# Two-layer decoder: fused add and maximum in the self-attention scores, and moved loads, halvings and normalisations

### What does this kernel compute?

```python
def _layernorm(x, axis=-1, eps=1e-05):
    m = jnp.mean(x, axis=axis, keepdims=True)
    v = jnp.var(x, axis=axis, keepdims=True)
    return (x - m) / jnp.sqrt(v + eps)

# self-attention, 16 heads of 8 (layer 0: causal mask; layer 1: relative bias added to the scores)
att = jnp.einsum('bhqd,bhkd->bhqk', q, k) * (1.0 / np.sqrt(D))
att = jnp.where(causal, att, -jnp.inf)
att = jax.nn.softmax(att, axis=-1)
out = jnp.einsum('bhqk,bhkd->bhqd', att, v)

x = x + L0_attn(layernorm(x));  x = x + L0_xattn(layernorm(x), ctx);  x = x + L0_moe(layernorm(x))
x = x + L1_attn(layernorm(x));  x = x + L1_xattn(layernorm(x), ctx);  x = x + L1_columns(layernorm(x))
```

### Which lines change?

In all pairs of both self-attentions (`FUSED`) the add and the maximum of a chunk become eight instructions, one for each head, that add the bias and give the row's maximum in one pass; `find_max` is empty there, and GpSimd waits for the add instead. Where the middle pair of a step is a self-attention pair, the next pair is normalised at the head of the step and no longer in quarter 1. The first two pairs of the wide attention are normalised on ScalarE, with a scale and a shift that GpSimd finds with two more operations. The first weight matrices are loaded by SyncE's queue behind the identity, and no longer as the first load of ScalarE's. ScalarE's first rounding of the wide weights moves from quarter 3 to quarter 2 of step 0; GpSimd's second subtraction that gives their lower half moves from quarter 2 of step 1 to the end of its quarter 3.

```diff
+    ON_SCALAR = (PAIRS, PAIRS + 1)
+
+    def find_shift(self, pool, slot):
+
+        count = slot - self.ON_SCALAR[0] + 1
+        pool.tensor_tensor(self.minus_mean[:, slot, :], self.zero_col[:, :], self.moments[:, slot, :, 0],
+                           ALU.subtract).then_inc(self.shift_step, 1)
+        pool.wait_ge(self.shift_step, 2 * count - 1)
+        pool.wait_ge(self.rstd_ready, slot + 1)
+        pool.tensor_tensor(self.shift[:, slot, :], self.minus_mean[:, slot, :], self.rstd[:, slot, :],
+                           ALU.mult).then_inc(self.shift_step, 1)
+
+    def normalise_on_scalar(self, act, slot, xn):
+
+        act.wait_ge(self.shift_step, 2 * (slot - self.ON_SCALAR[0] + 1))
+        for u in range(2):
+            last = act.activation(xn[:, u, :], self.x[:, 2 * (slot % PAIRS) + u, :], ACT.Identity,
+                                  bias=self.shift[:, slot, u:u + 1], scale=self.rstd[:, slot, u:u + 1])
+        return last
...
+    LEAST = -3.0e38
+    FUSED = tuple(range(2 * PAIRS))
+
+    def maxima_found(self, n, chunk):
+
+        return 4 * (n - sum(m < n for m in self.FUSED)) + chunk + 1
...
     def subtract_max(self, pool, p, chunk):
         c = (self.base + p) * 4 + chunk
-        wait_for(pool, self.s.max_ready, c + 1)
+        if self.base + p in self.FUSED:
+            wait_for(pool, self.s.biased_ready, c + 1)
+        else:
+            wait_for(pool, self.s.max_ready, self.maxima_found(self.base + p, chunk))
...
-        dve.tensor_tensor(self.buf.scores[:, chunk, :, 0:self.KL], self.banks_of(p, chunk)[:, :, 0:self.KL], bias,
-                          ALU.add).then_inc(self.s.biased_ready, 1)
+        scores, banks = self.buf.scores[:, chunk, :, 0:self.KL], self.banks_of(p, chunk)[:, :, 0:self.KL]
+        if self.base + p in self.FUSED:
+            for h in range(8):
+                last = dve.tensor_tensor_reduce(scores[:, h, :], banks[:, h, :], bias[:, h, :], 1.0, self.LEAST,
+                                                ALU.add, ALU.max, self.buf.row_max[:, chunk, h:h + 1])
+        else:
+            last = dve.tensor_tensor(scores, banks, bias, ALU.add)
+        last.then_inc(self.s.biased_ready, 1)
 
     def find_max(self, dve, p, chunk):
+        if self.base + p in self.FUSED:
+            return
...
+        ahead = middle is not None and middle.own
         if r == 0:
+            if ahead and upcoming:
+                upcoming.normalise(dve, upcoming_pair)
             if lean:
...
             if upcoming:
-                upcoming.normalise(dve, upcoming_pair)
+                if not ahead:
+                    upcoming.normalise(dve, upcoming_pair)
                 yield True
...
         if r == 0 and has(t):
+            if self.phase * PAIRS + t in self.core.ON_SCALAR:
+                wait_for(act, self.xnT_psum, t - 1)
+                self.core.normalise_on_scalar(act, self.phase * PAIRS + t, self.xn[:, t % 2, :, :]).then_inc(
+                    self.xn_ready, 1)
+                yield True
             wait_for(act, self.xnT_psum, t + 1)
...
         if r == 0 and has(t):
-            wait_for(dve, self.xnT_psum, t - 1)
-            self.core.normalise(dve, self.phase * PAIRS + t, self.xn[:, t % 2, :, :]).then_inc(self.xn_ready, 1)
+            if self.phase * PAIRS + t not in self.core.ON_SCALAR:
+                wait_for(dve, self.xnT_psum, t - 1)
+                self.core.normalise(dve, self.phase * PAIRS + t, self.xn[:, t % 2, :, :]).then_inc(self.xn_ready, 1)
             yield True
...
                     core.load_identity(sync, d["identity"])
+                    self0.load_matrices(sync)
                     core.load_pair(sync, d["x"], 1)
...
                         core.find_rstd(pool, step + 1)
+                        if step + 1 in core.ON_SCALAR:
+                            core.find_shift(pool, step + 1)
...
-                    if (step, r) in ((0, 3), (1, 2)):
-                        cross0.split_weights_gpsimd(pool, step)
+                    if (step, r) == (0, 3):
+                        cross0.split_weights_gpsimd(pool, 0)
                     for phase, t in active(step):
                         phase.gpsimd(pool, t, r)
+                    if (step, r) == (1, 3):
+                        cross0.split_weights_gpsimd(pool, 1)
...
-                        self0.load_weights(act)
+                        self0.load_columns(act)
...
-                    if (step, r) in ((0, 3), (1, 2)):
-                        cross0.setup_scalar(act, step)
+                    if (step, r) == (0, 2):
+                        cross0.setup_scalar(act, 0)
+                    if (step, r) == (1, 2):
+                        cross0.setup_scalar(act, 1)
```

More of the change, by code:

```diff
@@ L89, in __init__ @@
         self.rstd = self.sbuf("rstd", [TOK, slots, 2])
+        self.minus_mean, self.shift = self.sbuf("minus_mean", [TOK, slots, 2]), self.sbuf("shift", [TOK, slots, 2])
+        self.zero_col = self.sbuf("zero_col", [TOK, 2])
         self.eps_col, self.minus_half = self.sbuf("eps_col", [TOK, 2]), self.sbuf("minus_half", [TOK, 2])
@@ L95, in __init__ @@
             self.sem(what) for what in ("stats_ready", "moments_ready", "var_ready", "rstd_ready"))
+        self.shift_step = self.sem("shift_step")
     def sem(self, name):
@@ L160, in prepare_gpsimd @@
         pool.memset(self.eps_col[:, :], EPS)
+        pool.memset(self.zero_col[:, :], 0.0)
         pool.memset(self.minus_half[:, :], -0.5).then_inc(self.filled, 1)
@@ L243, in __init__ @@
             core.sem(f"{name}_{what}") for what in ("loaded", "prepared", "projected", "b_out_ready"))
-        self.scaled, self.w_scaled = core.sem(f"{name}_scaled"), core.sem(f"{name}_w_scaled")
+        self.scaled = core.sem(f"{name}_scaled")
+        if scale_q != 1.0:
+            self.w_scaled = core.sem(f"{name}_w_scaled")
         if relative is not None:
@@ L261, in __init__, with load_matrices, load_columns @@
         self.banks_probsT = psum[:, 6:8, :].rearrange("p b c -> p (b c)")
[L265 to L268, removed]
+    def load_matrices(self, eng):
+        loaded = self.core.early_w_loaded if self.base == 0 else self.loaded
+        eng.dma_start(self.w[:, :, :], self.dram["w"]).then_inc(loaded, 16)
+    def load_columns(self, eng):
+        loaded = self.core.early_loaded if self.base == 0 else self.loaded
+        eng.dma_start(self.cols[:, :], self.dram["cols"]).then_inc(loaded, 16)
     def load_mask(self, sync):
@@ L2194, in _ @@
                     sync.wait_ge(cross0.score_psum, 32)
-                    self1.load_weights(sync)
+                    self1.load_matrices(sync)
+                    self1.load_columns(sync)
                     self1.setup_sync(sync)
-                    cross1.load_weights(sync)
+                    cross1.load_matrices(sync)
+                    cross1.load_columns(sync)
                     cross1.setup_sync(sync)
```

### What did one profiled run look like?

How to read it: one execution, slowest core, us unless ns; L and a number is a source line. 1 busy time by engine, 2 the same in 40 slices (tenths; PEclk the granted TensorE clock), 3 DMA queues, 4 the chain that set the end, 5 groups by cost and what they waited for, 6 DMA issues and landing times.

```text
span 424.4 us, 8828 instructions; the slowest of 8 cores (418.9 to 424.4 us)
## 1 busy us (share of the span) xinstructions
PE 371.6 (88%) x3329; PEld 299.4 (71%) x3329; DVE 315.4 (74%) x743; ACT 225.7 (53%) x377; POOL 197.6 (47%) x242
## 2 busy tenths in 40 slices
PE   2769979889999999879999999859988999879784
PEld 1346657678798998779999999726665777556564
DVE  2589977768787866865667675698999888832885
ACT  1458852553644646362122324277888988763431
POOL 4596763312325722230253332476767667641542
PEclk9999996999999999999999999978999999975998
DMA  5600000000640000020078630000000000000001
GB/s 132 185 0 2 2 2 0 2 10 0 156 152 2 0 2 2 2 66 2 19 105 97 94 73 0 3 0 2 8 10 9 10 0 3 2 1 0 2 13 39
DMA packets 13206, 12.83 MB, mean 30 GB/s; under 512 B 4219, under 2 KB 11563, under 8 KB 12780
## 3 DMA queue, kind: packets, MB, share of 16 engines
q1 hardware_dynamic: 12732, 12.00, 13.4%
q10 hardware_dynamic: 432, 0.27, 0.2%
HBM read 9.64 MB, written 2.62 MB: 29 GB/s over the span
## 4 chain that ended last, share of the span: by engine, by line
PE 62%; DVE 19%; issue 9%; ACT 7%; POOL 1%; DMA 1%; POOLq 0%; DVEq 0%; ACTq 0%
PE banks L442 7%; PE banks L1388 6%; PE banks L431 5%; PE banks L458 4%; PE banks L1373 3%; PE banks L1374 3%; PE banks L1375 3%; PE banks L1066 3%; PE banks L1102 3%; PE banks L1077 3%; PE banks L1091 3%; DVE narrow_b_row_max L577 3%; DVE narrow_b_scores L571 2%; PE banks L1043 2%; PE banks L1797 2%
## 5 line engine op out<-in xcount | busy, mean ns | idle before, releaser
L362 POOL TENSOR_TENSOR narrow_b_scores<-narrow_b_scores,narrow_b_row_max 128x1024 f32<-128x1024 f32 (+1 forms) x32 | 49.6, 1561 | 16.9 <-DVE narrow_b_row_max L577 16.9
L1433 ACT ACTIVATE moe_gate<-banks 128x512 f32<-128x512 f32 x32 | 19.2, 599 | 57.0 <-PE banks L1375 57.0
L991 POOL TENSOR_TENSOR cross_probs<-cross_exps,cross_inv_sums 128x616 f32<-128x616 f32 x16 | 19.5, 1219 | 59.2 <-DVE cross_inv_sums L1259 59.2
L442 PE MATMUL banks<-ident,narrow_b_scores 128*128 128x128 f32 (+1 forms) x256 | 37.7, 294 | 5.7 <-ACT narrow_b_scores L495 4.7
L442 PEld LDWEIGHTS banks<-ident,narrow_b_scores 128*128 128x128 f32 (+1 forms) x256 | 30.3, 154 | 16.2 <-ACT narrow_b_scores L495 8.6
L1499 DVE TENSOR_TENSOR moe_hidden<-moe_gate,banks 128x512 f32<-128x512 f32 x32 | 22.0, 687 | 24.5 <-ACT moe_gate L1433 24.2
L501 ACT COPY narrow_b_probsT<-banks 128x1024 f32<-128x1024 f32 (+1 forms) x32 | 32.4, 1014 | 12.7 <-PE banks L442 12.4
L362 POOL TENSOR_TENSOR narrow_a_scores<-narrow_a_scores,narrow_a_row_max 128x1024 f32<-128x1024 f32 x16 | 30.2, 1899 | 15.1 <-DVE narrow_a_row_max L577 15.1
L1388 PE MATMUL banks<-moe_wd,moe_hidden 128*128 128x128 f32 x256 | 34.3, 277 | 0.3 <-DVE moe_weighted L1483 0.3
L495 ACT ACTIVATE narrow_b_scores<-narrow_b_scores 128x1024 f32<-128x1024 f32 (+1 forms) x32 | 28.8, 899 | 7.0 <-POOL narrow_b_scores L362 6.9
L1388 PEld LDWEIGHTS banks<-moe_wd,moe_hidden 128*128 128x128 f32 x256 | 31.2, 191 | 1.7 <-issue 1.6
(11 more groups left out here) (276 smaller groups left out, 1107.7 us busy)
## 6 DMA issues: line engine op xcount, KB each, us to landing
bias_lines<-self_line SPq DMA_DIRECT2D x1, 2048.0 KB, 23.8
moe_gate_raw<-in_moe_gate SPq DMA_DIRECT2D x1, 1024.0 KB, 6.0
moe_up_raw<-in_moe_up SPq DMA_DIRECT2D x1, 1024.0 KB, 9.9
moe_wd<-in_moe_down SPq DMA_DIRECT2D x1, 1024.0 KB, 13.3
self_bias<-bias_lines SPq DMA_DIRECT2D x1, 1024.0 KB, 7.8
x_all<-in_x SPq DMA_DIRECT2D x4, 128.0 KB, 5.3
cross_w_raw<-in_cross_wq SPq DMA_DIRECT2D x1, 512.0 KB, 6.5
cross_w_raw<-in_cross_wv SPq DMA_DIRECT2D x1, 512.0 KB, 12.3
```

The source lines that it names most:

```text
L362: pool.tensor_tensor(scores, scores, self.buf.row_max[:, chunk, :].unsqueeze(2).to_broadcast([TOK, 8, self.KL]), ALU.subtract).then_inc(se ...
L442: last = pe.transpose(self.banks_probsT[0:self.KL, h * TOK:(h + 1) * TOK], self.buf.scores[:, chunk, h, 0:self.KL], self.core.ident[:, :])
L991: pool.tensor_tensor(self.probs[:, r % 2, :, :], self.exps[:, r % 2, :, :], self.inv_sums[:, r % 2, :].unsqueeze(2).to_broadcast([TOK, 8, ...
L1433: act.activation(self.gate[:, e % 2, :, :], self.bank_gate[e % 2].rearrange("p (f t) -> p f t", f=self.F_TILES), ACT.Silu).then_inc(self.g ...
```

### What were the times without the change?

| | |
|---|---|
| time, median of 3 runs | 426.11 us (425.75 to 426.31) |
| time of the profiled execution | 426.16 us, with a span of 424.4 us on the slowest core |
| span of the cores | 418.9 to 424.4 us |
| PE busy (share of the span) | 371.6 us (88%) |
| PEld | 299.4 us (71%) |
| DVE | 315.4 us (74%) |
| ACT | 225.7 us (53%) |
| POOL | 197.6 us (47%) |
| chain that ended last | PE 62%, DVE 19%, issue 9%, ACT 7%, POOL 1%, DMA 1% |

### What did the forecast say?

VectorE, busy 12.86 of 13.00 us, was taken to bound the second self-attention's steps. Savings of some 4, perhaps 1, about 1.8, about 1.5 and 0.7 us were summed to about 9, giving 417 us, between 408 and 428.

### Faster or slower?

New time over old: 0.9856, so faster.

The changed kernel takes 419.9 us (median of 4 runs, 418.63 to 421.19) against 426.14 us: a ratio of 0.9856, with a 95% interval of 0.9821 to 0.9891. The profiled execution has a span of 416.9 us on its slowest core, 412.0 to 416.9 us over the eight.

What follows compares the result with a forecast made beforehand.

Steps and rivals of the forecast that it cites:

- the wide normalisation: First wide normalisation, 2.46 us on VectorE, moves to ScalarE; claimed to give about 1.5 us.
- the moved subtractions: In the first steps, earlier halvings of the wide weights were claimed to give perhaps 0.7 us.
- the fused pieces: Self-attention chunks at 2.16 us, 0.26 less: some 4 us in the second stage, perhaps 1 us in the first.
- the early normalisation: Next pair normalised at the step's head: 0.60 us after a 1.09 us wait, saving about 1.8 us once.
- VectorE's pace sets the second self-attention: Second self-attention: VectorE, busy 12.86 of 13.00 us, bounds the step, so cheaper chunks save 1.0 us a step.
- the wait would eat the gain elsewhere: Normalisation at the head: beyond the one saving of about 1.8 us, waiting for the scale eats most of the gain.
- The later weight load: Loading the first weight matrices later was claimed to give nothing.
- the 1 us that the fused pieces were to give there: First self-attention: less of the cheaper chunks' saving reaches the end, perhaps 1 us.

### Why was the prediction right in its direction and range, and wrong about the cause?

The prediction was 417 us, between 408 and 428; the kernel took 419.9, a fall of 6.2 us where 9 were forecast. The sum came near by luck: two terms that were far too small, the wide normalisation and the moved subtractions, made up for two that did not come, 5 us for the fused pieces and 1.8 for the early normalisation.

**The main cause.** The gain comes from two stalls in the first layer, not from the second self-attention. (1) The step in which the first pair's softmax runs fell from 16.9 to 12.7 us. GpSimd's subtractions that split the wide weights, 2.4 us each, no longer stand ahead of and between its score subtractions. With these moves and the moved loads alone the step took 12.4 us, and the kernel 422.0 us against 424.8 for the kernel before on the same chip. With only the rounding and the subtractions put back the step took 15.4 us; in the whole kernel's time (421.2 us) that is within the noise. (2) The step in which the wide attention starts fell from 26.3 to 20.8 us. There VectorE's normalisation of the wide attention's first pair stood behind a maximum of 1.21 us, met GpSimd's add and subtraction and took 2.46 us. TensorE waited 3.37 us for it, and behind the wait its granted clock, which has the levels 1.2 and 2.4 GHz, was lower: a mean of 0.77 over 15 us on the slowest core, and eight transposes of 128x128 took 1.91 us there where the changed kernel's took 1.04. The timeline of VectorE, GpSimd and TensorE in that step before, the same eight transposes after, and the window before:

```profile
60.88 1.21 DVE L577 TENSOR_REDUCE narrow_a_row_max<-narrow_a_scores 128x8 f32<-128x1024 f32 x1
...
61.80 0.73 POOL L370 TENSOR_TENSOR x_all<-x_all,self_b_out 128x256 f32<-128x256 f32 x1
62.48 1.90 POOL L362 TENSOR_TENSOR narrow_a_scores<-narrow_a_scores,narrow_a_row_max 128x1024 f32<-128x1024 f32 x1
...
64.52 0.69 PE L1012 MATMUL banks<-ident,cross_xn 128*128 128x128 f32 x2 [3.37 <-DVE cross_xn L139]
...
67.34 1.91 PE L442 MATMUL banks<-ident,narrow_a_scores 128*128 128x128 f32 x8
```
```profile
58.06 1.04 PE L481 MATMUL banks<-ident,narrow_a_scores 128*128 128x128 f32 x8
```
```profile
60.00:75.00 15.00, 11.63 (x98) 8.77 (x94) 12.29 (x22) 3.91 (x7) 6.06 (x6) 0.77 0.00 0
```

Either of two parts of the change cures this alone: without the fused pieces, but with ScalarE's normalisation, the step took 21.7 us; with the fused pieces, but the normalisation on VectorE, 21.0; without both, 26.4, with the granted clock at 0.77 again. (The kernel took 420.6, 419.8 and 422.0 us.)

**The step that failed: VectorE's pace sets the second self-attention, so a cheaper chunk makes its steps shorter by 1 us each.** The fused pieces were even cheaper than forecast: a chunk takes 1.7 us from start to start, where 2.16 was forecast and the add and the maximum took 2.26 by the same measure. But the four steps of that stage went from 56.4 to 57.7 us, and with everything but the fusion they took 57.1 and the kernel 420.6. These are windows of one whole step in the kernel before, in the one with everything but the fusion, and in the changed one (us, then busy us and count of TensorE, its weight load, VectorE, ScalarE and GpSimd, the granted clock, DMA share and GB/s):

```profile
303.03:316.09 13.06, 11.56 (x137) 8.18 (x133) 12.93 (x19) 11.49 (x19) 9.09 (x7) 1.00 0.04 8
```
```profile
296.20:309.64 13.44, 11.64 (x133) 8.24 (x134) 12.11 (x20) 11.68 (x19) 9.13 (x7) 1.00 0.03 7
```
```profile
296.32:309.79 13.47, 11.86 (x134) 8.27 (x132) 11.44 (x76) 11.60 (x18) 9.05 (x7) 1.00 0.03 8
```

VectorE's idle time in the step goes from 0.13 to 1.33 and 2.03 us. Of the idle time 1.16 us are the wait for the scale, that is for GpSimd's reciprocal deviation. This wait comes with the normalisation's place at the head of the step, and not with the fusion. In the kernel before two maxima of 2.31 us stood behind the statistics, while GpSimd found the scale, and the normalisation came later, between an add and a maximum. The fused pieces then take some 2.3 us less of VectorE in a step than the adds and maxima did, and lose them again: the normalisation at the head takes 2.52 us where it took 0.92 without them, and VectorE idles 0.7 us more, since it waits for TensorE's next scores (0.60 us in this step, 0.82 in the step before). That TensorE's next scores come late because a fused chunk reads its bank for 1.7 us, where the add read it for 1.2, was not tested apart.

```profile
303.71 2.31 DVE L577 TENSOR_REDUCE narrow_b_row_max<-narrow_b_scores 128x8 f32<-128x1024 f32 x2
```
```profile
292.48 0.29 DVE L613 CUSTOM_DVE_ANT_0 narrow_b_scores<-banks,self_bias 128x128 f32<-128x128 f32 x1 [0.82 <-PE banks L470]
```

The chain that ended last shows the trip to GpSimd and back at the head of a step of the changed kernel (start us, us, what):

```profile
283.10 0.26 DVE moments L127 x2
283.36 0.07 issue
283.43 0.19 POOL var_eps L132
283.70 0.71 POOL rstd L135
284.46 0.05 issue
284.51 0.12 DVE narrow_b_xn L162
284.64 0.46 issue
285.10 1.93 DVE narrow_b_xn L162
```

Busy time went down, but this trip and waits for GpSimd and TensorE came onto the chain.

**The normalisation at the head of the step was priced as 0.60 us and a wait of 1.09, and was to save 1.8 us once, in the first layer.** It waits 1.16 us and then takes 2.52, since GpSimd goes on from the scale straight to an add and a subtraction. Without the fused pieces GpSimd does the add and then waits 1.55 us for a maximum, and the pair takes 0.92 us. VectorE, and GpSimd beside it, in the changed kernel, and VectorE without the fused pieces:

```profile
284.51 2.52 DVE L162 TENSOR_SCALAR narrow_b_xn<-x_all,moments,rstd 128x128 f32<-128x128 f32 x2 [1.16 <-POOL rstd L135]
```
```profile
284.37 0.72 POOL L409 TENSOR_TENSOR x_all<-x_all,self_b_out 128x256 f32<-128x256 f32 x1
285.05 3.75 POOL L401 TENSOR_TENSOR narrow_b_scores<-narrow_b_scores,narrow_b_row_max 128x1024 f32<-128x1024 f32 x2
```
```profile
284.69 0.92 DVE L162 TENSOR_SCALAR narrow_b_xn<-x_all,moments,rstd 128x128 f32<-128x128 f32 x2 [1.16 <-POOL rstd L135]
```

In the changed kernel the pair ends at 287.03 us; GpSimd's first subtraction of 1.90 us ends at 286.95. The 1.8 us did not come either: in the step of the first layer that they were read from, the moves alone, with the normalisation in quarter 1, brought the pair from 3.5 to 0.76 us (medians of the cores), and the head added to them, with no fused pieces, made that step longer (14.0 us against 12.4; that kernel also has ScalarE's two normalisations, which come in later steps). That the wait would eat the gain elsewhere was right, and it ate more: without the fused pieces the four steps of the second self-attention took 57.1 us with the head and 56.4 without. But beside the fused pieces the head is what keeps the change from a loss: with the normalisation back in quarter 1 the four steps took 64.5 us and the kernel 429.4. There GpSimd's subtractions run without a pause, and in two of the steps the pair took 3.27 and 3.93 us.

**The terms that were mis-sized.** The wide normalisation was put at 1.5 us; the step gave 5.5: the sum took only a part of TensorE's wait of 3.37 us and left out the lower clock behind it. As the change stands, though, ScalarE's part in this is 0.2 us, since the fused pieces alone would have done it. The halvings, GpSimd's subtractions for the wide weights and their rounding, were put at 0.7 us; with the moved loads they gave 4.5 in their step alone, and 2.7 came back when they were put back into the changed kernel. The later weight load was put at nothing. VectorE waited only 0.23 us for the weights, but the first statistics, which wait for `x`, came 1.2 us earlier in all kernels with that load moved. Whether the load is the cause was not tested by itself. The fused pieces gave 1.1 us of it back in the first two steps (13.6 us in the kernels with them, 12.5 in those without), where they stand in front of the next statistics. So the first self-attention did not gain the 1 us that the fused pieces were to give there.

The waits of the normalisation for GpSimd agree with the Trainium skill, page "SBUF — State Buffer", section "Who interferes with whom": a VectorE instruction that uses its second pair of ports, as this form may, or that reads two tensors from SBUF, and a GpSimd instruction that reads SBUF exclude one another for the length of the one that started first. In the steps shown the normalisation ended 0.08 us behind the end of a GpSimd operation, and a form of it that reads the reciprocal deviation as a second tensor 0.14 us behind. By the same section an instruction with one input from SBUF and one from PSUM is free of this, and the trace agrees: the fused pieces that lay wholly within a GpSimd subtraction took 285 ns on the mean, and those clear of all of them 287.

**What stays open.** With the fused pieces and the normalisation in quarter 1, the four steps cost 8 us more than in the kernel before. An instruction that does not wait for GpSimd was not found in these runs, so the share of the wait in these 8 us was not separated from that of the place. The traces bound it. In the last of the four steps, in the same kernel and place, the pair took 2.24 us on three cores and the step 11.5, which is less than the 12.3 of the kernel before; on the others it took 3.8 to 3.9 us and the step 13.3 to 15.1. So in that step the price goes with the wait and not with the place. In the first of them the step took 20.4 us against 18.0 before whatever the pair took (2.3 to 3.8 us), so that these 2.4 us have another cause, which stays open.

### What carries over to other kernels?

A busy share of 99% on one engine does not tell that less of its work makes the step shorter: ask which wait the work was covering, and what an engine that gets its input earlier will then run beside. Before a short VectorE operation is placed, look at what GpSimd does at that moment; in this kernel a normalisation of two pieces took 0.59 to 3.93 us depending on it. A wait of some microseconds on TensorE may cost more than itself, as the 3.37 us did here in a step that gave 5.5, so look at the granted clock of the step behind it.

### What did the runs show of the hardware that was not expected?

A fused add and maximum over 128 elements out of PSUM starts every 0.21 us although each takes 0.29, and the reading of its accumulator, 83 ns, lies inside the next piece. A normalisation of two pieces took 0.60 us with GpSimd idle, 0.59 us beside GpSimd's two small operations for the scale, 0.92 us beside an add alone, 2.52 us beside an add and a subtraction, and up to 3.93 us beside subtractions without a pause.
